# One ring of variable places for expert weights, low halves in place, high halves a group further ahead

**Profile.** One profiled execution on the slowest core, in us unless ns is written; L12 is line 12 of the kernel. 1 busy time (PEld: TensorE's weight loads), 2 busy tenths in 40 slices (PEclk: granted clock), 3 DMA queues, 4 the chain that ended last, 5 costly groups with the idle time before them and its releaser, 6 DMA issues.

```text
span 176.1 us, 3035 instructions; the slowest of 8 cores (170.2 to 176.1 us)
## 1 busy us (share of the span) xinstructions
PE 164.0 (93%) x1112; PEld 132.2 (75%) x1112; DVE 109.2 (62%) x288; ACT 88.0 (50%) x162; POOL 22.4 (13%) x31
## 2 busy tenths in 40 slices
PE   6999999998989999898499997999999998999994
PEld 6764656786768899687387886888889976788892
DVE  4459356456989565951378579977755644765810
ACT  6306223489546397526555279268537562023510
POOL 2602131201097001000001100000000013110000
PEclk9999999999999999999969999999999999999999
DMA  6899982499106500079976720899799671000000
GB/s 115 219 318 289 275 331 69 160 279 259 56 0 238 182 4 0 0 241 267 320 223 234 261 100 2 271 361 378 234 327 343 234 232 68 4 0 0 0 4 30
DMA packets 9574, 30.50 MB, mean 173 GB/s; under 512 B 1484, under 2 KB 3543, under 8 KB 8024
## 3 DMA queue, kind: packets, MB, share of 16 engines
q1 hardware_dynamic: 9414, 30.30, 54.3%
q10 hardware_dynamic: 146, 0.01, 0.1%
HBM read 30.17 MB, written 0.13 MB: 172 GB/s over the span
## 4 chain that ended last, share of the span: by engine, by line
PE 77%; DVE 11%; DMA 5%; issue 3%; ACT 2%; POOL 0%; SPq 0%; DVEq 0%; ACTq 0%
PE ps L615 20%; PE ps L631 16%; PE ps L529 6%; PE ps L458 5%; PE ps L481 4%; PE ps L493 4%; DMA down_ring<-w_in 4%; DVE wup_l L1197 4%; PE ps L623 3%; PE ps L733 3%; PE ps L715 3%; PE ps L678 2%; PE ps L465 2%; PE ps L512 2%; DMA x<-x_in 1%
## 5 line engine op out<-in xcount | busy, mean ns | idle before, releaser
L631 PE MATMUL ps<-down_ring,ht 128*128 128x256 f32 (+1 forms) x138 | 34.3, 390 | 0.5 <-DMA down_ring<-w_in 0.5
L831 ACT ACTIVATE wup_h<-up_ring 128x1024 fp32r<-128x1024 f32 (+5 forms) x36 | 30.1, 889 | 9.0 <-DMA up_ring<-w_in 9.0
L1197 DVE TENSOR_TENSOR wup_l<-up_ring,wup_h 128x1024 fp32r<-128x1024 f32 (+4 forms) x32 | 31.3, 1009 | 0.0
L615 PE MATMUL ps<-wup_h,xt_h 128*128 128x512 f32 (+5 forms) x72 | 27.3, 385 | 2.0 <-DVE wup_l L1197 2.0
L631 PEld LDWEIGHTS ps<-down_ring,ht 128*128 128x128 f32 (+1 forms) x138 | 25.2, 194 | 4.0 <-issue 1.2
L615 PE MATMUL ps<-wup_l,xt_h 128*128 128x512 f32 (+5 forms) x72 | 25.2, 356 | 0.0
L913 ACT ACTIVATE s_act<-ps,rstd 128x512 f32<-128x512 f32 (+5 forms) x18 | 10.8, 602 | 20.2 <-PE ps L615 19.9
L615 PE MATMUL ps<-wup_h,xt_l 128*128 128x512 f32 (+5 forms) x72 | 19.7, 355 | 0.0
L458 PE MATMUL ps<-spare 128*128 128x128 f32 x106 | 17.4, 306 | 1.1 <-DVE spare L1393 1.1
L458 PEld LDWEIGHTS ps<-spare 128*128 128x128 f32 x106 | 16.0, 219 | 2.8 <-issue 1.4
L414 POOL TENSOR_TENSOR rstd<-var_eps,mhalf 128x1 f32<-128x1 f32 x8 | 4.4, 550 | 107.9 <-DVE var_eps L1056 107.9
(11 more groups left out here) (197 smaller groups left out, 231.1 us busy)
## 6 DMA issues: line engine op xcount, KB each, us to landing
up_ring<-w_in SPq DMA_DIRECT2D x11, 1024.0 KB, 6.8
down_ring<-w_in SPq DMA_DIRECT2D x12, 512.0 KB, 6.1
down_ring<-w_in SPq DMA_DIRECT2D x4, 384.0 KB, 7.0
up_ring<-w_in SPq DMA_DIRECT2D x2, 768.0 KB, 6.3
ct<-ctx_t SPq DMA_DIRECT2D x2, 512.0 KB, 6.7
cn<-ctx_n SPq DMA_DIRECT2D x1, 1024.0 KB, 12.1
up_ring<-w_in SPq DMA_DIRECT2D x2, 512.0 KB, 8.0
rest_w<-rest_in SPq DMA_DIRECT2D x1, 1024.0 KB, 15.3
```

The source lines that it names most:

```text
L615: last = pe.matmul(dst, src[:, k, :], half[:, a:a + group.width], start=p == 0, stop=p == len(parts) - 1)
L631: last = pe.matmul(ps[:, Y_BANK, 0:D], ht[0:size, g % 2, a:a + P], down_ring[0:size, slot, c * D:(c + 1) * D], start=first and c == 0, sto ...
L831: return act.activation(dst, src, ACT.Copy)
L1197: last = dve.tensor_tensor(wup_l[g % 2][:, c], up_ring[:, g % UP_SLOTS, c], wup_h[g % HIGH_SLOTS][:, c].bitcast(F32), ALU.subtract)
```

**Old kernel.**

| | before |
|---|---|
| time, median of 3 runs | 177.36 us |
| the profiled execution's own time | 178.0 us |
| its span on the slowest core (core 0) | 176.1 us |
| spans of the eight cores | 170.2 to 176.1 us |
| TensorE busy on that core | 164.0 us (93%) |
| VectorE, ScalarE, GpSimd busy | 109.2, 88.0, 22.4 us |
| read from HBM | 30.17 MB, 172 GB/s over the span |

**Reference program.**

```python
x = x + L0_attention(layernorm(x), context)      # top-54 scores
x = x + L0_experts(layernorm(x))                 # 8 experts, gelu, top 2, and a shared one
x = x + L1_attention(layernorm(x), context)      # 32 heads, rms-normed q and k
x = x + L1_experts(layernorm(x))                 # 8 experts, silu(x w1) * (x w3), top 2, shared
x = x + L2_attention(layernorm(x), context, mask)
x = x + L2_experts(layernorm(x))                 # 64 experts, top 8, shared
x = x + L3_retention(layernorm(x), context)
x = x + L3_experts(layernorm(x))                 # 8 experts, top 2, shared
```

**Change tried.** Up weights are loaded into one ring of 12800 columns (`up_ring`), where each group takes as many columns as it has. `low_ring` is the same memory under the rounded type: the low half is written over the loaded weights. A place is therefore free when the up products of the groups that last lay there are done, and no longer when their low half is made. The ring's last 4608 columns cover tiles of the first two attentions (`attn0_w`, `b1`, `kv_w`, key norms), with waits of their own. High halves go to a ring of 8192 columns, the end of which first holds the keys (`kf`, `kt`). High halves are copied four groups ahead and not three, low halves made three ahead and not two; the second layer's third group gets its high half during attention 1 and its low half from GpSimd. The loads are listed in another order.

```diff
+RING, HIGHS = 12800, 8192
+EARLY_AT = RING - EARLY
+KF_AT = HIGHS - K * T - B * D
+def places(sizes, room):
+    spans, at = [], 0
+    for n in sizes:
+        at = 0 if at + n > room else at
+        spans.append((at, at + n))
+        at += n
+    over = [max([j for j in range(i) if spans[j][0] < b and spans[j][1] > a], default=None) for i, (a, b) in enumerate(spans)]
+    return spans, over
+RING_SPANS, RING_OVER = places([g.down_at for g in GROUPS], RING)
+HIGH_SPANS, HIGH_OVER = places([g.down_at for g in GROUPS[SPLIT0:]], HIGHS)
+LATER_LOADS = sorted([(RING_OVER[g], 0, g) for g in range(11, len(GROUPS))] + [(g - DOWN_SLOTS + 2, 1, g) for g in range(8, len(GROUPS))])
-POOL_SPLIT = [BASE[1], BASE[1] + 1]
-UP_SLOTS, DOWN_SLOTS = 3, 4
-HIGH_SLOTS = 3
+POOL_SPLIT = [BASE[1], BASE[1] + 1, BASE[1] + 2]
+UP_SEMS, DOWN_SLOTS = 8, 4
...
             def load_up(g):
-                n, last = GROUPS[g].down_at, g - UP_SLOTS
-                if 0 <= last < SPLIT0:
-                    sp.wait_ge(up_ps, last + 1)
-                elif last in POOL_SPLIT:
-                    sp.wait_ge(wup_rest, pool_lows(last))
-                elif last >= SPLIT0:
-                    sp.wait_ge(wup_lo, lows(last))
-                sp.dma_start(up_ring[:, g % UP_SLOTS, 0:n], w_in[g][:, 0:n]).then_inc(up_loaded[g % UP_SLOTS], 16)
+                n, (a, b) = GROUPS[g].down_at, RING_SPANS[g]
+                if RING_OVER[g] is not None:
+                    sp.wait_ge(up_ps, RING_OVER[g] + 1)
+                if b > EARLY_AT:
+                    sp.wait_ge(y_ps, 1)
+                if b > EARLY_AT + 2 * K * D:
+                    sp.wait_ge(z_ready, SPLIT0)
+                if b > KV_AT:
+                    sp.wait_ge(vals_ps, 2)
+                if b > KV_AT + 2 * K * D:
+                    sp.wait_ge(sk_ready, 2 * len(UNITS) if b > RING - B * HEADS1 else 1)
+                sp.dma_start(weights(g, 0, n), w_in[g][:, 0:n]).then_inc(loaded(g)[0], 16)
...
             load_down(1)
+            load_up(3)
             load_down(2)
+            load_up(4)
...
+            load_down(3)
+            load_up(5)
...
-            load_up(3)
-            load_up(4)
-            for g in range(5, len(GROUPS)):
-                load_up(g)
-                load_down(g - 2)
-            load_down(len(GROUPS) - 2)
-            load_down(len(GROUPS) - 1)
+            load_up(6)
+            load_up(7)
+            load_down(4)
+            load_down(5)
+            load_up(8)
+            load_down(6)
+            load_down(7)
+            load_up(10)
+            load_up(9)
+            for _, second, g in LATER_LOADS:
+                if second:
+                    load_down(g)
+                else:
+                    load_up(g)
...
-            def high_up(g):
-                half, n = up_parts(g)
-                act.wait_ge(up_loaded[g % UP_SLOTS], 16 * (g // UP_SLOTS + 1))
-                if g - HIGH_SLOTS >= SPLIT0:
-                    act.wait_ge(up_ps, g - HIGH_SLOTS + 1)
-                for c in (slice(0, half), slice(half, n)):
-                    copy(wup_h[g % HIGH_SLOTS][:, c], up_ring[:, g % UP_SLOTS, c]).then_inc(wup_hi, 1)
+            def high_up(g, parts=(0, 1)):
+                act.wait_ge(*loaded(g))
+                if HIGH_OVER[g - SPLIT0] is not None:
+                    act.wait_ge(up_ps, SPLIT0 + HIGH_OVER[g - SPLIT0] + 1)
+                elif HIGH_SPANS[g - SPLIT0][1] > KF_AT:
+                    act.wait_ge(kt_ps, B // 2)
+                    act.wait_ge(ksq_ready, len(TASKS))
+                for a, b in [halves_of(g)[p] for p in parts]:
+                    copy(highs(g, a, b), weights(g, a, b)).then_inc(wup_hi, 1)
...
-                    if n and i < count - 1 and g0 + i + 3 < len(GROUPS):
-                        high_up(g0 + i + 3)
-                if n and g0 + count + 2 < len(GROUPS):
-                    high_up(g0 + count + 2)
+                    if n and i < count - 1 and g0 + i + 4 < len(GROUPS):
+                        high_up(g0 + i + 4)
+                if n and g0 + count + 3 < len(GROUPS):
+                    high_up(g0 + count + 3)
...
+                if u in (1, 3):
+                    high_up(BASE[1] + 2, parts=[u // 2])
...
-            high_up(BASE[1] + 2)
+            high_up(BASE[1] + 3)
             experts(1)
...
             def low_up(g, parts=(0, 1)):
-                half, n = up_parts(g)
-                if g - 2 >= SPLIT0:
-                    dve.wait_ge(up_ps, g - 1)
                 for p in parts:
...
-                        if i + 2 < count:
-                            low_up(g0 + i + 2)
-                        elif g0 + count < len(GROUPS):
-                            low_up(g0 + count, parts=[i + 2 - count])
+                        if g0 + i + 3 < len(GROUPS):
+                            low_up(g0 + i + 3, parts=[0] if i + 1 == count else (0, 1))
...
-                low_up(BASE[2] + 1, parts=[0])
+                low_up(BASE[2] + 2, parts=[1])
...
-                low_up(BASE[2] + 1, parts=[1])
...
-                low_up(BASE[3] + 1, parts=[0])
+                low_up(BASE[3] + 2, parts=[1])
...
-                low_up(BASE[3] + 1, parts=[1])
```

More of the change, by code:

```diff
@@ L91 @@
 MAXW = 512
-UPW = max(g.down_at for g in GROUPS)
 DOWNW = max(g.down_cols for g in GROUPS)
 SPLIT0 = BASE[1]
-POOL_SPLIT = [BASE[1], BASE[1] + 1]
-UP_SLOTS, DOWN_SLOTS = 3, 4
-HIGH_SLOTS = 3
+POOL_SPLIT = [BASE[1], BASE[1] + 1, BASE[1] + 2]
+UP_SEMS, DOWN_SLOTS = 8, 4
 WARM_START = 6
@@ L142, in sb_early @@
             return early.enter_context(nc.sbuf_tensor(name, shape, F32))
+        sb_early("ring_only", [P, EARLY_AT])
         attn0_w = sb_early("attn0_w", [P, 2, K, D])
+        b1 = sb_early("b1", [P, F0_HIDDEN])
         kv_w = sb_early("kv_w", [P, K, 2 * D])
-        b1 = sb_early("b1", [P, F0_HIDDEN])
-        kss, k_y, k_a, k_b, k_h = (sb_early(n, [P, B * HEADS1]) for n in ("kss", "k_y", "k_a", "k_b", "k_h"))
+        kss, k_a, k_b, k_h, k_y = (sb_early(n, [P, B * HEADS1]) for n in ("kss", "k_a", "k_b", "k_h", "k_y"))
         early.close()
-        sb("covered", [P, EARLY])
-        with nc.sbuf_tensor("kf", [P, B, D], F32) as kf:
-            pass
[L153 to L157, removed]
+        with nc.sbuf_tensor("up_ring", [P, RING], F32) as up_ring:
+            pass
+        low_ring = sb("low_ring", [P, RING], F32R)
+        turned_keys = ExitStack()
+        turned_keys.enter_context(nc.sbuf_tensor("highs_only", [P, KF_AT], F32))
+        kf = turned_keys.enter_context(nc.sbuf_tensor("kf", [P, B, D], F32))
+        kt = turned_keys.enter_context(nc.sbuf_tensor("kt", [P, K, T], F32))
+        turned_keys.close()
+        high_ring = sb("high_ring", [P, HIGHS], F32R)
         xt_h, xt_l = sb("xt_h", [P, K, P], F32R), sb("xt_l", [P, K, P], F32R)
@@ L162, in program @@
         g3 = sb("g3", [P, 2, P])
-        up_ring, down_ring = sb("up_ring", [P, UP_SLOTS, UPW]), sb("down_ring", [P, DOWN_SLOTS, DOWNW])
+        down_ring = sb("down_ring", [P, DOWN_SLOTS, DOWNW])
         b2 = sb("b2", [FFN[0].experts + 1, D])
@@ L223, in program @@
             "b1_hi", "b1_lo", "b1_ps", "b1_ready", "gb_ps", "gb_ready"))
-        up_loaded = [sem(f"up_loaded{s}") for s in range(UP_SLOTS)]
+        up_loaded = [sem(f"up_loaded{s}") for s in range(UP_SEMS)]
         down_loaded = [sem(f"down_loaded{s}") for s in range(DOWN_SLOTS)]
@@ L267, in router, with weights, low_halves, highs @@
             return rest_w[:, a:a + FFN[n].gate_rows]
-        def up_parts(g):
+        def weights(g, a, b):
+            first = RING_SPANS[g][0]
+            return up_ring[:, first + a:first + b]
+        def low_halves(g, a, b):
+            first = RING_SPANS[g][0]
+            return low_ring[:, first + a:first + b]
+        def highs(g, a, b):
+            first = HIGH_SPANS[g - SPLIT0][0]
+            return high_ring[:, first + a:first + b]
+        def halves_of(g):
             n = GROUPS[g].down_at
-            return n // 2, n
+            return (0, n // 2), (n // 2, n)
+        def loaded(g):
+            return up_loaded[g % UP_SEMS], 16 * (g // UP_SEMS + 1)
         def lows(g):
@@ L362, in _ @@
             sp.dma_start(rest_w[:, GATE_AT[0]:], rest_in[:, GATE_AT[0]:]).then_inc(ld_gates, 16)
+            KV_AT = EARLY_AT + 2 * K * D + F0_HIDDEN
             def load_up(g):
-                n, last = GROUPS[g].down_at, g - UP_SLOTS
-                if 0 <= last < SPLIT0:
-                    sp.wait_ge(up_ps, last + 1)
-                elif last in POOL_SPLIT:
-                    sp.wait_ge(wup_rest, pool_lows(last))
-                elif last >= SPLIT0:
-                    sp.wait_ge(wup_lo, lows(last))
-                sp.dma_start(up_ring[:, g % UP_SLOTS, 0:n], w_in[g][:, 0:n]).then_inc(up_loaded[g % UP_SLOTS], 16)
+                n, (a, b) = GROUPS[g].down_at, RING_SPANS[g]
[10 more added lines that the diff above has]
+                sp.dma_start(weights(g, 0, n), w_in[g][:, 0:n]).then_inc(loaded(g)[0], 16)
```

(25 more changed lines are left out.)

**Effect.** The edit saved 4.0% of the run time.

The kernel takes 170.93 us after the change (median of 4 runs, 169.76 to 171.59) beside 177.35 us before: a ratio of 0.9601, 95% interval 0.9558 to 0.9644, so 4.0% faster (the two medians by themselves give 0.9638, or 6.4 us, which lies in the interval). In some executions the cores of one die show a lower clock: every ratio leaves these out, while the medians of the experiments include them, which matters only for the last one (171.76 us with such an execution, 170.82 us without). The profiled execution took 171.56 us; its slowest core is core 0 again, with a span of 169.7 us (176.1 before), and the eight spans now lie between 166.6 and 169.7 us (170.2 to 176.1).

What follows compares the result with a forecast made beforehand. TensorE was taken as the expert stages' limit, stopped mostly by operand splitting; 5.7 us of stops plus 1.7 us of clock make 7.4, less 1.3 leaves 6.1, so 177.4 - 6.1 = 171.3 us, range 168.8 to 174.0.

Steps and rivals of the forecast that it cites:

- ScalarE's order of work: Second expert stage: in-order copies waited 2.89 and 2.15 us for next-stage weights, the needed activation behind them; TensorE stood 2.35 us.
- the room of the ring: Room for about six full groups: groups 9 and 10 fetched during the attention before, group 11 after group 5's products.
- the loads of groups 9 to 11: Up-weight loads to be issued sooner: 9 and 10 during the attention before, 11 once group 5's products are done.
- a stop of 0.5 us for a down load: Expert stages: TensorE's stop for a second-half load, 0.5 us, counted among the stops to be removed.
- 5.7 us of stops: TensorE in expert stages: 3.2 us for VectorE's hidden products, 2.0 us for low halves, 0.5 us for a second-half load.
- 1.7 us of clock: The 12.2 us after the long stop's stretch: mean granted clock 0.86 of 2.4 GHz, about 1.7 us of lost speed.
- 1.3 us for a stage's last group: Deduction for the last group's remaining chain from activation to hidden product to turn, and for the added copies: 1.3 us.
- way to the other side: ScalarE still waits for loads at its queue's head, some 2 us more: 179.4 us; slower by over 1% given chance 0.03.

Runs made afterwards that it cites:

- the last one: Kernel after the change, but up weights of groups 3 to 6 and down weights of group 3 held until group 0's up products are done: 171.76 us, ratio 0.9650.

**Why the prediction was right.**

The forecast was 171.3 us, 168.8 to 174.0, and 170.93 us came. The main cause of the gain is that weights are loaded sooner: late loads no longer hold up TensorE in the second expert stage, nor at the end of the first, which gives 2.4% of the time. The second cause is that high and low halves are made one group further ahead, which gives 1.6%. A stage here is an expert stage with the attention behind it; the experts of the second, third and fourth have split weights. Point by point:

- The bound was named as ScalarE's order of work: a copy to a high half that waits for its load holds up the activation behind it, and TensorE stands. In the kernel before, two such copies in the second stage waited 2.89 and 2.15 us and TensorE stood 2.35 us; after the change none waits there and the stop is gone. Shown: with all of the change kept and only the loads of groups 9 and 10 (the first two of the third stage) issued at about 73 us again, ScalarE waited 5.54 us at such a copy, TensorE 4.38 us, and the time was 177.89 us, 1.0005 of before (0.9955 to 1.0054). This shows the mechanism and not its size in the kernel before: three up loads were then issued within 1.3 us, and with old halves as well the time was 180.04 us, 1.0164 of before (1.0059 to 1.0268). Nor does every such wait cost time: in the third stage copies still wait for loads, 7.7 us in all on core 0, and TensorE does not stop there.
- Loads issued sooner: with the new list but halves made at the old distance the kernel took 173.17 us, 0.9756 of before (0.9664 to 0.9848), 2.4% or 4.3 us. Halves made one group further ahead: the rest of the 4.0%, 1.6% or 2.8 us. The traces give the same for the halves: without them the second, third and fourth stage were longer by 1.13, 1.12 and 0.61 us, 2.9 us in all, on every core alike.
- The prediction said that the room of the ring moves the loads. The room alone does nothing: with the whole old list and its waits put back, and halves at the old distance, the new layout took 178.70 us, 1.0008 of before (0.9969 to 1.0046). By the code the ring is what allows the earlier issue and the longer distance; the list and the distance take it. The Trainium skill, page "Perfetto Trace Analysis", section Optimization Strategy, says that consistent bubbles on the engine that should be saturated can mean too little room for the next tile. The trace before has such a gap, TensorE's stop for low halves ahead of the third group of each of the three split stages (0.73, 0.88 and 0.39 us); the run with the layout alone shows that room without halves further ahead leaves it, 2.0 us in all.
- The prediction named the loads of groups 9 to 11. They are only a part of the loads' 4.3 us, perhaps half: with the loads from group 9 on put back to the old order the ratio was 0.9877 (0.9794 to 0.9959), 1.2% from the 0.9756 without, and the two intervals overlap. The other part lies in the loads up to group 8, of which the prediction had only a stop of 0.5 us for a down load. That stop, at the end of the first expert stage, was 0.5 to 0.9 us on four cores in the profile before; these cores came to the second stage later than their neighbours, by 0.64 to 1.70 us, and had the longer second stages; why that goes together is not shown.
- The sum was 5.7 us of stops (hidden products, low halves, the down load) and 1.7 us of clock, 7.4 us, less 1.3 us for a stage's last group, whose chain of activation, hidden product and turn was to stay, and for the two copies added to attention 1; that left 6.1 us. On core 0 the stages gained 8.60 us, 2.5 us more. The 1.3 us were mis-sized: nothing of the kind stayed, and the added copies cost nothing (the first stage is 40.9 us on all cores, with them and without). The other 1.2 us are more than the stops: the halves gave 2.9 us for 2.0 us of stops, the first stage 0.76 us for a stop of 0.50 us. The total fell near the forecast because that core's attention 0 ended 2.17 us later than in the profile before. Two misses cancelled, and that was luck. The late start is a spread between cores and runs: holding the added early loads back left it (attention 0's sum starts at 18.82 to 22.91 us by core, 18.71 to 21.79 us with those loads early).
- The clock: on core 0 of the kernel before, the low stretch came behind a stop of TensorE of 2.35 us, at a mean of 0.60 of the 2.4 GHz level from 89 to 93 us, which is about 1.6 us of the higher level's work. With the stop gone it stayed at 1.00 in that stretch; with the late loads it fell again, to 0.59 from 84 to 88 us, behind a stop of 4.38 us.
- The prediction's way to the other side, copies four groups ahead that wait for loads and 179.4 us, is real, as the late loads show, but it ended level with before (177.89 us), since the halves' 2.8 us stayed gained. It did not happen in the change itself, because groups 9 and 10 land during attention 1.

**What to carry to other kernels.**

Here a copy that waited for a load held up the activation behind it on the same engine and so stopped another engine: look for the wait there and not at the engine that is idle, ask what behind it is needed meanwhile, when the load was issued and what held that issue. More room paid here only with a list of loads and a distance of the work ahead that use it; test the three apart. The trace's slowest core shows stops that other cores do not have: read a stage's length on all cores first, since what is common to all and what is one core's bad luck have different cures.

**What the runs showed of the hardware.**

In the kernel before, the stops for late loads fall on one core of each neighbouring pair (0 and 1, 2 and 3, and so on). Cores 0, 3, 4 and 6 had second stages of 33.44, 30.86, 30.92 and 32.75 us, and their neighbours 1, 2, 5 and 7 had 28.53, 29.24, 28.93 and 28.74 us; with the whole old list in the new ring it was cores 1, 3, 4 and 7. The windows from 76 to 80 us of cores 0 and 1, before the change (length, then busy time and count of PE, PEld, DVE, ACT, POOL, then clock, DMA share, GB/s):

```profile
76.00:80.00 4.00, 4.00 (x29) 3.72 (x29) 1.79 (x6) 1.18 (x2) 0.00 (x0) 1.00 0.93 288
...
76.00:80.00 4.00, 4.00 (x29) 3.77 (x27) 1.79 (x6) 2.94 (x4) 0.00 (x0) 1.00 0.99 375
```

Core 0 got 288 GB/s and core 1 375, together 663; the other three pairs got 682, 684 and 690. The Trainium skill, page "HBM Reference", section Specifications (TRN2), gives about 716 GB/s to a pair of cores that share a memory domain; the four sums lie 26 to 53 GB/s under it, and no run here had one core of a pair loading alone.

The traces say which core of a pair it is. Five kernels have late loads in the second stage: the kernel before, and those with the loads of groups 9 and 10 late (halves new and old), with the old order from group 9 on, and with the whole old list. In 19 of their 20 pairs the core that began its second stage later, by 0.04 to 2.98 us, had the longer one; in the one exception the two differ by 0.12 us. That the later core is served later, and so stops, fits these rows; no experiment here moved one core of a pair against the other, so the cause is not shown.
